# Folded router and keys, a new order of the pairs, and all maxima subtracted on GpSimd by four heads at a time

### What is the reference?

```python
h = layernorm(x)
q, k, v = heads(h @ Wq + bq), heads(ctx @ Wk + bk), heads(ctx @ Wv + bv)   # 16 heads of 16
scores = alpha * 4 * (q . k) / (|q| + |k|)**2
x = x + merge(softmax(scores) @ v) @ Wo + bo
h = layernorm(x)
probs = softmax(h @ Wr)                 # 8 experts
w, idx = top_k(probs, 2);  w = w / sum(w)
for each token: x += sum over its 2 experts of w_e * (gelu(h @ W1[e] + b1[e]) @ W2[e] + b2[e])
```

### Which lines change?

It is best read in five parts, all in the attention stage. (1) GpSimd subtracts all maxima from `tw`, in operations of four heads; the split into `mhl` and the matmuls with `negb` go. VectorE signals each half (`tma`, `tm`). (2) The logits come without a transposed second layernorm: the router's centred weights are multiplied into `Wo` in the setup and sit as eight more columns in the output projection, and as eight more in the query projection; GpSimd scales the latter part (`first_logits`), VectorE adds both and multiplies by the reciprocal deviation later. (3) The keys are transposed once, and ScalarE writes them twice with a mask by partition (`mine`), instead of two padded copies `ku` by GpSimd and four transposes. (4) Keys and values share a bank (`kv`), queries take their own turn, and each turn names its bank. (5) Every engine's list of pieces has a new order.

```diff
     "act_tanh": ["th0", "t20", "th1", "t21", "th2", "t22", "th3", "t23"],
-    "dve_max": ["tm0", "tm1", "tm2", "tm3"],
-    "pool_max": ["mh0", "ml0", "ml1", "mh2", "ml2", "ml3"],
+    "dve_max": ["tma0", "tm0", "tma1", "tm1", "tma2", "tm2", "tma3", "tm3"],
+    "pool_max": ["mla0", "ml0", "mla1", "ml1", "mla2", "ml2", "mla3", "ml3"],
     "pe_turn": ["ta0", "tt0", "ta1", "tt1", "ta2", "tt2", "ta3", "tt3"],
     "act_exp": ["ex00", "ex01", "ex10", "ex11", "ex20", "ex21", "ex30", "ex31"],
     "pe_values": ["pv0", "pv1", "pv2", "pv3"],
-    "pe_first0": ["xct0", "qk0", "v0"],
-    "pe_first1": ["xct1", "qk1", "v1"],
-    "pe_stack0": ["stq0", "stk0"],
-    "pe_stack1": ["stq1", "stk1"],
+    "pe_first0": ["xct0", "v0", "qk0"],
+    "pe_first1": ["xct1", "v1", "qk1"],
     "dve_second0": ["x10", "lm0ve"],
...
-    ("lg0", -2, "rl_0", None), ("qte0", 0, "qte0", None), ("kte0", 0, "kte0", None), ("ex20", -1, "ex20", None),
...
+    ("oc0", -5, "ote", 0, 2), ("ex30", -5, "ex30", None, 1), ("rank", -7, "rpos", None, 0), ("ex31", -5, "ex31", None, 2),
...
-    wo_sb = alloc(ctx, "wo_sb", [P, DC, D], F32)
+    wo_sb = alloc(ctx, "wo_sb", [P, DC, D + NE], F32)
...
-        ku = pair(a, "ku", [P, 2, 2, 4, 2, DK], F32)
+        head_no = alloc(a, "head_no", [P, 1], I32)
+        mine = [alloc(a, f"mine{odd}", [P, 1], F32) for odd in range(2)]
-        mhl = alloc(a, "mhl", [P, 2, 8], BF16)
-        negb = alloc(a, "negb", [P, P], BF16)
...
             def project(b, p):
-                pe.wait_ge(*at(f"xce{b}", p + 1))
-                g = pe_turn(pe, f"qk{b}", p)
+                g = pe_turn(pe, f"kv{b}", p)
                 if p == 0:
                     pe.wait_ge(*at("set_p", 2 * NSPLIT))
                     pe.wait_ge(*dma("set_w", 3))
-                pe.matmul(g[:, :], ones_b[0:RROWS, :], bqp[:, :], start=True, stop=False)
-                for k in range(DC):
-                    pe.matmul(g[:, 0:D], xct[b][:, k, :], wq_sb[:, k, :], start=False, stop=False)
+                pe.matmul(g[:, 0:D], ones_b[0:RROWS, :], bqp[:, NE + D:NE + 2 * D], start=True, stop=False)
                 pe.wait_ge(*dma(f"ldc{b}_{p % 2}", p // 2 + 1))
                 for k in range(DC):
-                    ins = pe.matmul(g[:, D:2 * D], cin[b][:, p % 2, k, :], wk_sb[:, k, :], start=False, stop=(k == DC - 1))
+                    pe.matmul(g[:, 0:D], cin[b][:, p % 2, k, :], wk_sb[:, k, :], start=False, stop=(k == DC - 1))
+                for k in range(DC):
+                    ins = pe.matmul(g[:, D:2 * D], cin[b][:, p % 2, k, :], wv_sb[:, k, :], start=(k == 0), stop=(k == DC - 1))
+                ins.then_inc(sig(f"v{b}"), 1)
+                g = pe_turn(pe, f"q{b}", p)[:, D - NE:2 * D]
+                pe.wait_ge(*at(f"xce{b}", p + 1))
+                if p == 0 and b == 0:
+                    pe.wait_ge(*at("set_wrc", 1))
+                pe.matmul(g, ones_b[0:RROWS, :], bqp[:, 0:NE + D], start=True, stop=False)
+                for k in range(DC):
+                    ins = pe.matmul(g, xct[b][:, k, :], wq_sb[:, k, :], start=False, stop=(k == DC - 1))
                 ins.then_inc(sig(f"qk{b}"), 1)
-                g = pe_turn(pe, f"v{b}", p)
+
+            def router_mean():
+                pe.wait_ge(*at("set_ones", 1))
+                pe.wait_ge(*dma("set_wr", 1))
                 for k in range(DC):
-                    ins = pe.matmul(g[:, 0:D], cin[b][:, p % 2, k, :], wv_sb[:, k, :], start=(k == 0), stop=(k == DC - 1))
-                ins.then_inc(sig(f"v{b}"), 1)
+                    ins = pe.matmul(pv_ps[:, 504:504 + NE], ones_f[:, :], wr_sb[:, k, :], start=(k == 0), stop=(k == DC - 1))
+                ins.then_inc(sig("set_wrm"), 1)
...
+            def fold_router():
+                pe.wait_ge(*at("set_woc", 1))
+                pe.wait_ge(*at("set_bo", 1))
+                for k in range(DC):
+                    for j in range(DC):
+                        ins = pe.matmul(pv_ps[:, 384 + k * NE:384 + (k + 1) * NE], pt[1][:, 0, (2 * k + j) * P:(2 * k + j + 1) * P],
+                                        wq_sb[:, j, 0:NE], start=(j == 0), stop=(j == DC - 1))
+                ins.then_inc(sig("set_fold"), 1)
...
             def stack(b, p):
                 pe.wait_ge(*at(f"un{b}", p + 1))
-                g = pe_turn(pe, f"qte{b}", p)
+                g = pe_turn(pe, f"qk_t{b}", p)
                 for k in range(2):
                     src = qu[b][:, 8 * k:8 * k + 8, :].rearrange("p h d -> p (h d)")
-                    ins = pe.transpose(g[:, k * P:(k + 1) * P], src, idf[:, :])
-                ins.then_inc(sig(f"stq{b}"), 1)
-                g = pe_turn(pe, f"kte{b}", p)
+                    pe.transpose(g[:, k * P:(k + 1) * P], src, idf[:, :])
                 for k in range(2):
-                    for odd in range(2):
-                        o = (2 * k + odd) * P
-                        src = ku[b][:, k, odd, :, :, :].rearrange("p g s d -> p (g s d)")
-                        ins = pe.transpose(g[:, o:o + P], src, idf[:, :])
+                    src = qk[:, b, NE + D + k * P:NE + D + (k + 1) * P]
+                    ins = pe.transpose(g[:, (2 + k) * P:(3 + k) * P], src, idf[:, :])
                 ins.then_inc(sig(f"stk{b}"), 1)
...
             def turned(n, i, p):
                 h = n % 2
-                if i == 0:
-                    pe.wait_ge(*at(f"ml{n}" if h else f"tm{n}", p + 1))
+                pe.wait_ge(*at(f"ml{n}" if i else f"mla{n}", p + 1))
                 g = pe_turn(pe, f"ex{n}{i}", p)
                 for j in range(4):
-                    ins = pe.matmul(g[:, j * P:(j + 1) * P], tw[h][:, i, j, :], idf[:, :], is_transpose=True,
-                                    start=(j == 0), stop=(h == 1 and j == 3))
-                if h == 0:
-                    if i == 0:
-                        pe.wait_ge(*at(f"ml{n}", p + 1))
-                    for j in range(4):
-                        for part in range(2):
-                            m = mhl[:, part, 4 * i + j:4 * i + j + 1].to_broadcast([P, P])
-                            ins = pe.matmul(g[:, j * P:(j + 1) * P], m, negb[:, :], start=False, stop=(j == 3 and part == 1))
+                    ins = pe.transpose(g[:, j * P:(j + 1) * P], tw[h][:, i, j, :], idf[:, :])
                 ins.then_inc(sig(f"tt{n}" if i else f"ta{n}"), 1)
...
             def project_out(b, p):
-                g = pe_turn(pe, f"wo{b}", p)
+                g = pe_turn(pe, f"wo{b}", p)[:, 0:D + NE]
                 if p == 0 and b == 0:
                     pe.wait_ge(*at("set_bo", 2 * NSPLIT))
-                pe.matmul(g[:, 0:D], ones_b[0:RROWS, :], bop[:, :], start=True, stop=False)
+                    pe.wait_ge(*at("set_brc", 2 * NSPLIT))
+                    pe.wait_ge(*at("set_wom", 1))
+                pe.matmul(g, ones_b[0:RROWS, :], bop[:, :], start=True, stop=False)
                 pe.wait_ge(*at("ote", 2 * p + b + 1))
                 for k in range(DC):
-                    ins = pe.matmul(g[:, 0:D], ot[:, k, :], wo_sb[:, k, :], start=False, stop=(k == DC - 1))
+                    ins = pe.matmul(g, ot[:, k, :], wo_sb[:, k, :], start=False, stop=(k == DC - 1))
                 ins.then_inc(sig("wo"), 1)
-
-            def turn_y(b, p):
-                g = pe_turn(pe, f"xu{b}", p)
-                pe.wait_ge(*at(f"y{b}", p + 1))
-                for k in range(DC):
-                    ins = pe.transpose(g[:, k * P:(k + 1) * P], xn2[b][:, k * P:(k + 1) * P], idf[:, :])
-                ins.then_inc(sig(f"xu{b}"), 1)
-
-            def logits(b, p):
-                g = pe_turn(pe, f"lg{b}", p)
-                pe.wait_ge(*at("xue", 2 * p + b + 1))
-                for k in range(DC):
-                    ins = pe.matmul(g[:, 0:NE], xn2t[:, k, :], wr_sb[:, k, :], start=(k == 0), stop=(k == DC - 1))
-                ins.then_inc(sig("lg"), 1)
...
             def stack(b, p):
-                act.wait_ge(*at(f"stq{b}", p + 1))
+                act.wait_ge(*at(f"stk{b}", p + 1))
                 if p:
                     act.wait_ge(*at(f"su{2 * b + 1}", p))
-                act.activation(qt[b][:, :, :], turn(f"qte{b}", p)[:, 0:2 * P].rearrange("p (j t) -> p j t", t=P),
-                               ACT.Copy).then_inc(sig(f"qte{b}"), 1)
-                act.wait_ge(*at(f"stk{b}", p + 1))
-                act.activation(kt[b][:, :, :, :].rearrange("p k o t -> p (k o t)"), turn(f"kte{b}", p)[:, :],
-                               ACT.Copy).then_inc(sig(f"kte{b}"), 1)
+                g = turn(f"qk_t{b}", p).rearrange("p (j t) -> p j t", t=P)
+                act.activation(qt[b][:, :, :], g[:, 0:2, :], ACT.Copy)
+                if p == 0 and b == 0:
+                    act.wait_ge(*at("set_mine", 3))
+                for odd in range(2):
+                    ins = act.activation(kt[b][:, :, odd, :], g[:, 2:4, :], ACT.Identity, scale=mine[odd][:, :])
+                ins.then_inc(sig(f"kte{b}"), 1)
...
```

(309 more changed lines are left out.)

410 lines of the change are left out of this document (132 added, 278 removed), and 13 rows, old and new, of the table TURNS.

### What does the profiler show before the change?

How to read it: one execution, slowest core, us unless ns; L and a number is a source line. 1 busy time by engine, 2 the same in 40 slices (tenths; PEclk the granted TensorE clock), 3 DMA queues, 4 the chain that set the end, 5 groups by cost and what they waited for, 6 DMA issues and landing times. The chain is left out here.

```text
span 914.7 us, 30080 instructions
## 1 busy us (share of the span) xinstructions
PE 867.1 (95%) x10189; PEld 756.1 (83%) x10189; DVE 649.9 (71%) x2574; ACT 591.0 (65%) x1205; POOL 451.3 (49%) x509
## 2 busy tenths in 40 slices
PE   3999999999999999999888899999999999999995
PEld 2778887887877877788667899999999999999984
DVE  6567788787877778787876677876666666666654
ACT  2688787887888878877675556555555555555442
POOL 7345666759667596676554432443222222322232
PEclk9899999999999999999989999999999999999998
DMA  5212323233222443243333963443233333333221
GB/s 160 71 32 89 95 68 113 63 95 125 72 85 94 140 159 111 86 162 118 124 110 110 369 198 56 102 95 51 49 52 52 49 49 49 55 50 52 46 26 24
DMA packets 61892, 84.78 MB, mean 93 GB/s; under 512 B 9872, under 2 KB 55312, under 8 KB 59568
## 3 DMA queue, kind: packets, MB, share of 16 engines
q1 hardware_dynamic: 47504, 64.26, 22.4%
q0 software_dynamic: 13296, 18.00, 11.6%
q10 hardware_dynamic: 944, 0.60, 0.2%
HBM read 49.86 MB, written 31.92 MB: 89 GB/s over the span
## 5 line engine op out<-in xcount | busy, mean ns | idle before, releaser
L1662 POOL DMA_INDIRECT out<-yw,rb x71 | 110.5, 1556 | 262.1 <-DVE yw L1454 221.7
L991 ACT ACTIVATE h<-s_ps,b1t,inv 128x128 f32<-128x128 f32 x288 | 104.7, 467 | 90.9 <-PE s_ps L738 90.2
L991 ACT ACTIVATE h<-u_ps,b1t,inv 128x128 f32<-128x128 f32 x280 | 102.0, 467 | 89.2 <-PE u_ps L738 89.2
L1433 DVE TENSOR_SCALAR hs<-h,hsc 128x512 f16<-128x512 f32 (+1 forms) x146 | 70.7, 484 | 110.0 <-ACT h L991 107.3
L1167 DVE CUSTOM_DVE_ANT_0 tw<-th,s_ps 128x128 f32<-128x128 f32 x512 | 111.4, 281 | 37.4 <-issue 23.7
L883 ACT ACTIVATE pt<-gen,escale 128x512 f32<-128x512 f32 x128 | 86.9, 680 | 40.4 <-PE gen L528 34.7
L1435 DVE SCALAR_TENSOR_TENSOR hs<-h,hsc,hs 128x512 f16<-128x512 f32 (+1 forms) x146 | 107.6, 737 | 5.2
L738 PE MATMUL s_ps<-xt,w1s 128*128 128x128 f16 x1728 | 102.9, 219 | 0.5 <-DVE xt L1420 0.5
L738 PE MATMUL u_ps<-xt,w1s 128*128 128x128 f16 x1680 | 101.8, 221 | 0.9 <-DVE xt L1420 0.6
L1615 POOL DMA_INDIRECT xrec<-rec,idx x64 | 72.0, 1124 | 61.6 <-DVE idx L1284 46.0
L762 PE MATMUL pv_ps<-w2s_sb,hs 128*128 x864 | 100.7, 273 | 0.4 <-issue 0.3
(11 more groups left out here) (243 smaller groups left out, 1657.6 us busy)
## 6 DMA issues: line engine op xcount, KB each, us to landing
wl<-L_ffn_W SPq DMA_DIRECT2D x16, 1024.0 KB, 6.3
rb<-xrec SPq DMA_DIRECT2D x71, 132.5 KB, 2.1
w2s<-wst SPq DMA_DIRECT2D x8, 1024.0 KB, 9.1
w2s_sb<-w2s SPq DMA_DIRECT2D x8, 1024.0 KB, 6.2
xin<-x SPq DMA_DIRECT2D x32, 128.0 KB, 2.4
cin<-ctx SPq DMA_DIRECT2D x32, 128.0 KB, 2.2
xres<-x SPq DMA_DIRECT2D x32, 128.0 KB, 2.5
out<-x SPq DMA_DIRECT2D x30, 128.0 KB, 2.4
```

Of the source, the lines that this page charges most:

```text
L991: ins = act.activation(h32[n % HBANKS][:, m % width, :], hbank[n % HBANKS][:, o:o + SLOT], ACT.Gelu, scale=inv1[:, bass.ds(ex, 1)].bitcast ...
L1433: dve.tensor_scalar(hi, h, scale, None, ALU.mult).then_inc(sig("hi"), 1)
L1662: pool.indirect_dma_start(out[:, :], bass.IndirectOffsetOnAxis(ap=rb[j][:, D + NE:D + NE + 1], axis=0), yw[s % 2][:, :], None, compute_op= ...
```

### What were the times without the change?

| | before |
|---|---|
| time, median of 3 (lowest to highest) | 921.47 us (919.67 to 922.91) |
| the profiled execution's own time | 916.49 us |
| its span | 914.7 us |
| granted TensorE clock, mean over the span | 0.983 |
| TensorE (PE) busy | 867.1 us, 95% |
| VectorE (DVE) busy | 649.9 us, 71% |
| ScalarE (ACT) busy | 591.0 us, 65% |
| GpSimd (POOL) busy | 451.3 us, 49% |

### Faster or slower?

New time over old: 0.9553, so faster.

| | before | changed |
|---|---|---|
| median (lowest to highest) | 920.57 us (916.48 to 922.91) | 880.75 us (875.53 to 889.24) |
| ratio, 95% interval | | 0.9553 (0.9491 to 0.9615) |
| span of the profiled execution | 914.7 us | 872.7 us |
| first expert matmul (line 738 before, 746 now) starts at | 501.9 us | 460.3 us |
| the span from there on | 412.8 us | 412.4 us |

The changed kernel's profiled execution (875.53 us) was the fastest of its four, and the ratio leaves out the slowest, 889.24 us at a granted clock of 0.975.

What follows compares the result with a forecast made beforehand. TensorE was taken to bound the attention pairs. 3.1 us less a pair, fifteen times, gave 46 us, with 1 or 2 us given back by the setup and about a microsecond saved at the end: 876 us, range 856 to 902.

Steps and rivals of the forecast that it cites:

- TensorE binds the pairs, and 5.0 us a pair go: Attention stage: TensorE, busy 39.1 to 39.7 of 40 us, sets the time; 4.2 us of matmuls and 0.8 us of key transposes go.
- the 23.2 us of the sum: Attention pairs: TensorE's need a pair after the change, down from 28.2 us to about 23.2 us.
- A pair takes 28.6 us before and 25.5 us after, 3.1 us less: Attention stage: the period of a pair falls from about 28.6 to 25.5 us, fifteen times, 46 us in all.
- the loss between four engines at 23 to 24 us: Attention pairs: fixed order and three PSUM banks can't keep four engines at 23 to 24 us full, so the period is 25.5 us.
- GpSimd needs 23.6 us a pair: Attention pairs: GpSimd's 20.0 us gains 3.8 us of subtractions and 1.6 us of tiny operations, and loses 1.8 us.
- The setup gives back 1 or 2 us: Before the pairs: folding the router into the output weights lengthens the setup by 1 or 2 us.
- The expert stage keeps its length: After about 500 us: the expert stage keeps its matmuls and loses only the last pair's logits, about a microsecond.
- The way to the other side, GpSimd holding up each head group and the clock falling: Attention pairs: GpSimd delays transposes, TensorE idles, its clock falls; period 29 us, 928 us total; chance of slower 0.05.

### Why it came out at 881 us: TensorE's relief, and room on the others to take it up

**The main cause.** The attention stage was bound by TensorE, and the change took about 4.6 us of TensorE's work out of each pair. Put back as idle matmuls, with all else as in the changed kernel, this work brought the time from 880.8 to 915.4 us: 34.7 of the 39.8 us gained hang on it. The half of it that stands for the maxima alone, 2.5 us a pair, put back, gave 894.3 us.

**In the kernel before, half of the relief gave little.** With the maxima's matmuls left out of it, 2.4 us a pair, the time fell only from 920.3 to 911.6 us, and with GpSimd's normalisation made cheap as well it was 907.3 us; the intervals of the two ratios overlap. The whole relief was not tried there. Two readings stay open. These matmuls may lie where TensorE has slack in either kernel: left out of the one they gave 0.77 us a pair, put into the other they cost 0.88 us. Or the old order holds the kernel back: TensorE waits there 6.7 us in 200 us for factors that VectorE writes, a wait that the changed kernel doesn't have. For a share of the second speaks a comparison at nearly the same load. That last kernel had some 2.1 us a pair more work on TensorE than the changed one and took 907.3 us; the changed kernel with 2.5 us put back took 894.3 us. The 13 us between them belong to the order, the handover by halves and the new path of logits and keys together. No run moved only the order.

**The gain also needs the others on time.** With the old form of GpSimd's normalisation the changed kernel took 901.0 us, and with the maxima subtracted by eight heads at a time 901.4 us.

Point by point:

- *TensorE binds the pairs, and 5.0 us a pair go.* Right. The work put back in like number measured 4.6 us a pair. TensorE's busy time shows only part of the relief: it fell from 98.0 to 95.7% of 200 us, so from 28.5 to 25.4 us a pair, and not to the 23.2 us of the sum. The weight loads show it better, 23.2 us a pair before (159.4 us in 200, times 29.12 / 200) and 19.7 us after (148.1 us in 200, times 26.57 / 200). The Trainium skill says in "Trainium Kernel Development and Optimization", Performance Expectations, that busy time of matmuls is a bad metric of how close a kernel is to its limit, and that the busy share of weight loads is a good one, beside the share of peak arithmetic that is reached. This trace agrees: the matmuls' share fell by 2 points, from 98 to 96%, and that of the weight loads by 6, from 80 to 74%.
- *A pair takes 28.6 us before and 25.5 us after, 3.1 us less.* Mis-sized at both ends. Counted over twelve pairs it was 29.12 us, since pairs alternate between 28.6 and 29.7 us, and it is 26.57 us: 2.55 us less. The step that failed is the size of the loss between four engines at 23 to 24 us: I allowed 1.5 us over 24 us, and it is 2.6 us (TensorE's 28.5 us less 4.6 us are 23.9 us). What the loss consists of was not taken apart. The kernel with eight heads at a time shows one kind: waits of handover, some 1.1 us a pair more there, which no engine's sum contains.
- *GpSimd needs 23.6 us a pair.* The sum is near, 86.3 us in 100, so 22.9 us, but by errors against each other. The subtractions were reckoned at 1.90 us a group, 7.6 us a pair. A half takes 1.04 us undisturbed, and about one half a pair takes 3.1 us, beside VectorE's f16 operation, which makes 10.2 us a pair (eight times 1.279 us). Much of that loss is not new: before, the same VectorE operation made GpSimd's reciprocal root of the second layernorm take 2.6 us for 0.56 us in every other pair, so its mean was 1.01 us, and it is 0.56 us now. And I took the normalisation as unchanged, while its new form saves 0.67 us each, 2.7 us a pair. This miss mattered: with the old form the changed kernel took 901.0 us, at the upper edge of the range.
- *The setup gives back 1 or 2 us.* It gave back 5.6 us until the first scores. The way from the last scores to the first expert matmul, for which I had about a microsecond, gained 3.1 us.
- *The expert stage keeps its length.* Right: 412.8 and 412.4 us.
- *The way to the other side, GpSimd holding up each head group and the clock falling.* It didn't come: the profiled pairs of the changed kernel have the full clock from 200 to 400 us. But it is real: with GpSimd's old normalisation TensorE's granted clock was 0.91 of full speed over 100 us, part of them at 1.2 GHz after TensorE had idled, and half of the gain was gone.

So the terms were 46 us less for the pairs, 1 or 2 us more for the setup and a microsecond less at the end, against 44.1 less, 5.6 more and 3.5 less. The total is 5 us off, and that it is so near is partly luck. The forecast counted 3.1 us fifteen times. What the steady pairs gained, 2.55 us, is 38 us in fifteen. The other 6 us came behind the steady pairs, where the last ones run out: the way from there to the last scores took 50.9 us before and 38.9 us after. No term of the forecast had that.

### What carries over to other kernels?

When the bounding engine has been relieved, put the removed work back as idle work, in parts: the cost of each part tells how much of it was slack. Here the maxima's 2.5 us a pair cost 0.9 us, and the other 2.1 us on top cost 1.5 us more; they were put back in this sequence alone, so which part lies nearer to the limit stays open. An engine that moves into the path between two others can need its work cut to the size in which the producer delivers it: a whole in place of two halves cost 20.7 us, with less work in sum, in an order laid out for halves. And time each form of an operation on a slow engine in the trace before its cost is carried over: adding a negated mean from its own tile in place of subtracting the mean took less than half the time.

### What did the runs show of the hardware?

**The form of a GpSimd operation.** Each row is the first normalisation, from the view of one line's instructions: minimum, median and maximum in ns. The kernel before, the changed kernel, and the changed kernel with the old form:

```profile
L1559 POOL TENSOR_SCALAR xn<-xin,ln_mv,ln_rstd x32: 1223/1224/1812, 5.3 to 418.9; 128x256 f32<-128x256 f32 x32
```

```profile
L1604 POOL TENSOR_SCALAR xn<-xin,ln_less,rstd x32: 549/554/592, 5.7 to 395.3; 128x256 f32<-128x256 f32 x32
```

```profile
L1604 POOL TENSOR_SCALAR xn<-xin,ln_mv,rstd x32: 1219/1228/1271, 5.7 to 424.1; 128x256 f32<-128x256 f32 x32
```

Subtracting a mean and multiplying takes 1.22 us, adding the negated mean and multiplying 0.55 us, on the same 128x256 f32; with the second form put into the kernel before it took 0.56 us there too. The mean was read from a tile two columns wide in the one and from a tile of its own in the other, so the operation and the operand's tile changed together; which of the two it is was not taken apart.

**GpSimd and VectorE shut each other out.** The timeline of the changed kernel, 252 to 256 us (two subtractions on GpSimd in one row):

```profile
252.08 4.08 POOL L1627 TENSOR_TENSOR tw<-tw,tm 128x512 f32<-128x512 f32 x2
252.47 2.79 DVE L1383 SCALAR_TENSOR_TENSOR w1s<-wl,wsc,w1s 128x2048 f16<-128x2048 f32 x1
```

Undisturbed these are 2 x 1.04 us and 2.35 us. GpSimd took 2.0 us longer and VectorE 0.44 us: VectorE began at 252.47 and seems to have stood until GpSimd's first subtraction was done, and the second then until VectorE was through. With eight heads at a time one subtraction took 3.87 us for 1.90 beside the same VectorE operation, and in six cases that operation took 4.05 us. The kernel before shows it as well, on an indirect DMA of 2.18 us where the median is 1.10 us, and on an operation of one column, which takes 0.56 us otherwise:

```profile
291.80 2.34 DVE L1342 SCALAR_TENSOR_TENSOR wst<-wl,wsc,wst 128x2048 f16<-128x2048 f32 x1
291.96 2.60 POOL L1567 TENSOR_TENSOR lm_rstd<-lm_var,mhalf 128x1 f32<-128x1 f32 x1 [3.49 <-DVE lm_var L1104]
```

The Trainium skill describes it in "SBUF — State Buffer", SBUF: two separate sides, as an exclusive lock on a shared pair of ports: either a VectorE operation with two SBUF inputs, against a GpSimd operation that reads SBUF, or the GpSimd operation holds it for its whole instruction, whichever starts first. The trace agrees, with 2.0 us lost on one side and 0.44 us on the other.
